# Feed-forward up products as four 128-row passes and a paired 64-row pass, and a reordered stage between the attentions

## The edit

In the stage between the attentions the parts of a step are put in another order on each engine, the transposes of `cx` move one step earlier, and the first of four rotations is taken ahead of the others on DVE and POOL. In the feed-forward, features 0 to 127 and 128 to 191 replace the two halves of 96. Features 128 to 191 stand twice on the partitions, so that high x high and low x high share one 128-row pass (`twices` with `gb`), and the remaining 64-row product of each of the two weights uses its own half of the rows. The value blocks have 17 columns (`VW`) in place of 32, and the load of ones and zeros (`vfill`) is a memset.

```diff
+VW = HD + 1
@@ project_qkv_1, sync
-        WLOADS = 9
+        WLOADS = 8
-            sp.dma_start(vst[:, :, :, :, :, HD:32].rearrange("p s r k j c -> p (s r k j) c"), hbm["vfill"]).then_inc(loaded_w, 16)
@@ gpsimd
+            nc.gpsimd.memset(vst[:, :, :, :, :, HD:VW], 1.0).then_inc(filled, 1)
+                if t.has(2):
+                    add_turned(t, [0])
                 if t.has(1):
                     (msq, rms)
                 if t.has(2):
+                    add_turned(t, range(1, GT))
@@ tensor: the new order of a step
+            def step(t):
+                if t.has(1):
+                    pe.wait_ge(c_out, 2 * (t.item(1) + 1))
+                if t.has(3):
+                    i, s = t.item(3), t.slot(3)
+                    for k in range(GT):
+                        pe.wait_ge(rotated, GT * i + k + 1)
+                        for a in range(4):
+                            mm = nc.tensor.transpose(tr[0:D2, a, k * P:k * P + P], rot[:, s, k, a * D2:a * D2 + D2], ident[:, :])
...
                 if t.has(1):
                     (8 products of cT and wp into pr)
...
+                if t.has(2):
+                    i, s = t.item(2), t.slot(2)
+                    pe.wait_ge(hn_done, GT * (i + 1))
+                    need(pe, lo_out, 4 * (i - 1) + 2)
+                    for h in range(2):
+                        turn(h, lambda k: hn[:, s, k, h * D2:h * D2 + D2], turned_h)
                     pe.wait_ge(h_out, 2 * (i + 1))
+                    project(t, range(GT - 1))
+                if t.has(0):
+                    i, s = t.item(0), t.slot(0)
+                    pe.wait_ge(loaded, 32 * (i + 1))
+                    need(pe, lo_out, 4 * (i - 2))
+                    for h in range(2):
+                        turn(2 + h, lambda k: cx[:, s, k, h * D2:h * D2 + D2], turned_c)
+                if t.has(2):
+                    project(t, [GT - 1])
@@ vector: lo (t.has(3)) first, then add, statistics, rope(t, [0]), y, rope(t, range(1, GT))
@@ feed_forward_1, tensor
-                        for w, b in ((w1, 0), (w3, 1)):
-                            products = [(x, y, a) for x, y in ((0, 0), (0, 1), (1, 0)) for a in range(2)]
-                            for x, y, a in products:
-                                mm = nc.tensor.matmul(up[:, 2 * (f % 2) + b, :], w[:, x, a, f * P:f * P + P], gT[:, y, a, :],
-                                                      start=((x, y, a) == products[0]), stop=((x, y, a) == products[-1]))
+                        columns = slice(f * P, f * P + P)
+                        for b in range(2):
+                            pairs = ((highs, gh), (highs, gl), (lows, gh), (twices, gb))
+                            for k, (w, right) in enumerate(pairs):
+                                nc.tensor.matmul(up[:, 2 * (f % 2) + b, :], w[:, b, columns], right[:, :], start=(k == 0), stop=False)
+                        for b, right in ((0, gb), (1, gz)):
+                            rows = slice(64 * b, 64 * b + 64)
+                            mm = nc.tensor.matmul(up[:, 2 * (f % 2) + b, :], rests[rows, columns], right[rows, :], start=False, stop=True)
@@ scalar
-                    for a in range(2):
-                        act.wait_ge(turned_g, 2 * i + a + 1)
-                        nc.scalar.activation(gT[:, 0, a, :], tr[0:D2, a, :], ACT.Copy, scale=ln[:, a:a + 1]).then_inc(g_hi, 1)
+                    act.wait_ge(turned_g, 2 * i + 1)
+                    nc.scalar.activation(gh[:, :], tr[:, 0, :], ACT.Copy, scale=ln[:, 0:1]).then_inc(g_hi, 1)
+                    act.wait_ge(turned_g, 2 * i + 2)
+                    nc.scalar.activation(gz[64:P, :], tr[64:P, 1, :], ACT.Copy, scale=ln[64:P, 1:2]).then_inc(g_hi, 1)
+                    nc.scalar.activation(gb[0:64, :], tr[0:64, 1, :], ACT.Copy, scale=ln[0:64, 1:2]).then_inc(g_hi, 1)
...
+                        act.wait_ge(gn_done, (GT + 1) * i + GT)
+                        nc.scalar.activation(gn[:, :, D:2 * P], gn[:, :, P:D], ACT.Copy).then_inc(gn_done, 1)
@@ vector: gl and the upper half of gb, each after the high part
@@ both attentions
+            nc.vector.memset(ps_o[:, :], 0.0).then_inc(built, 1)
-                            mm = nc.tensor.matmul(ps_o[g:g + 32, :], V[:, s, KT * a + kt, j, :], ...)
+                            mm = nc.tensor.matmul(ps_o[g:g + VW, :], V[:, s, KT * a + kt, j, :], ...)
```

More of the change, by code:

```diff
@@ L1043, in step @@
                             sp.dma_start(dst.rearrange("b f c h n -> c (b f h) n"), tile[:, s, 2 * a:2 * a + 2, :].bitcast(F32)).then_inc(stored_qkv, 16)
+                if t.has(1):
+                    i, s = t.item(1), t.slot(1)
+                    waits(sp, (loaded_w, 16 * WLOADS), (stored_y, 32 * i),
+                          (y_done, GT * (i + 1)))
+                    sp.dma_start(groups("t1")[bass.ds(i, 1)].rearrange("g p k c -> p (g k) c"), t1[:, s, :, :]).then_inc(stored_y, 16)
+                    sp.dma_start(groups("y")[bass.ds(i, 1)].rearrange("g p k c -> p (g k) c"), y[:, s, :, :]).then_inc(stored_y, 16)
             march(sp, step, n, depth, unroll)
@@ L1054, in _, with add_turned @@
             pool.wait_ge(filled, 2)
+            nc.gpsimd.memset(vst[:, :, :, :, :, HD:VW], 1.0).then_inc(filled, 1)
+            pool.wait_ge(filled, 3)
+            def add_turned(t, ks):
+                i, s = t.item(2), t.slot(2)
+                for k in ks:
+                    if k == 0:
+                        need(pool, turned_r, 4 * (i - 1))
+                    pool.wait_ge(roped, 2 * (GT * i + k + 1))
+                    need(pool, rotated, GT * i + k)
+                    nc.gpsimd.tensor_tensor(rot[:, s, k, :], r1[:, k % 2, :], r2[:, k % 2, :], ALU.add).then_inc(rotated, 1)
             def step(t):
@@ L1087, in turn, with project @@
                 mm.then_inc(done, 1)
-            def step(t):
[L1091 to L1097, removed]
-                if t.has(1):
[L1099 to L1104, removed]
+            def project(t, ks):
+                i = t.item(2)
+                for k in ks:
+                    need(pe, roped, 2 * (GT * i + k - 1))
+                    for h in range(2):
+                        mm = nc.tensor.matmul(out[:, k % 2, 0:2 * D], hT[:, h, k * P:k * P + P], wT[:, h, 0:2 * D], start=(h == 0), stop=(h == 1))
+                    mm.then_inc(out_ready, 1)
+                    need(pe, v_out, GT * i + k - 1)
+                    if t.has(1) and k == 0:
+                        pe.wait_ge(added, 2 * (t.item(1) + 1))
+                    for h in range(2):
+                        mm = nc.tensor.matmul(pr[:, k % 2, 0:D], hT[:, h, k * P:k * P + P], wT[:, h, 2 * D:3 * D], start=(h == 0), stop=(h == 1))
+                    mm.then_inc(out_ready, 1)
+            def step(t):
+                if t.has(1):
+                    pe.wait_ge(c_out, 2 * (t.item(1) + 1))
[5 more added lines that the diff above has]
+                            mm = nc.tensor.transpose(tr[0:D2, a, k * P:k * P + P], rot[:, s, k, a * D2:a * D2 + D2], ident[:, :])
+                            if k == GT - 1:
+                                mm.then_inc(turned_r, 1)
                 if t.has(1):
                     i = t.item(1)
-                    pe.wait_ge(c_out, 2 * (i + 1))
                     need(pe, added, 2 * i)
@@ L1115, in step @@
                             mm.then_inc(projected, 1)
[L1116 to L1125, removed]
-                if t.has(2):
-                    i = t.item(2)
-                    pe.wait_ge(h_out, 2 * (i + 1))
[L1129 to L1139, removed]
+                if t.has(2):
+                    i, s = t.item(2), t.slot(2)
+                    pe.wait_ge(hn_done, GT * (i + 1))
+                    need(pe, lo_out, 4 * (i - 1) + 2)
+                    for h in range(2):
+                        turn(h, lambda k: hn[:, s, k, h * D2:h * D2 + D2], turned_h)
+                    pe.wait_ge(h_out, 2 * (i + 1))
+                    project(t, range(GT - 1))
[3 more added lines that the diff above has]
+                    need(pe, lo_out, 4 * (i - 2))
+                    for h in range(2):
+                        turn(2 + h, lambda k: cx[:, s, k, h * D2:h * D2 + D2], turned_c)
+                if t.has(2):
+                    project(t, [GT - 1])
             march(pe, step, n, depth, unroll)
@@ L1145, in step @@
             def step(t):
[L1146 to L1157, removed]
                 if t.has(3):
@@ L1163, in step @@
                         nc.scalar.activation(hi[:, s, a, :], tr[0:D2, a, :], ACT.Copy, scale=1.0 if a < 2 else QSCALE).then_inc(hi_out, 1)
+                if t.has(2):
+                    i = t.item(2)
+                    need(act, out_ready, 2 * GT * i)
+                    for h in range(2):
+                        act.wait_ge(turned_h, 2 * i + h + 1)
+                        nc.scalar.activation(hT[:, h, :], tr[0:D2, h, :], ACT.Copy, scale=ln[:, h:h + 1]).then_inc(h_out, 1)
                 if t.has(1):
```

(83 more changed lines are left out.)

114 lines of the change are left out of this document (44 added, 70 removed).

## The computation

```python
hn = _rmsnorm(x, w_ln1)
q, k, v = hn @ w_q.T, hn @ w_k.T, hn @ w_v.T            # 192 -> 192 each, 12 heads of 16
q, k = _rope(q, cos, sin), _rope(k, cos, sin)
...
h = x + ctx @ w_o.T
g = _rmsnorm(h, w_ln2)
ffn = jax.nn.silu(g @ w_ffn_w1.T) * (g @ w_ffn_w3.T) @ w_ffn_w2.T    # 192 -> 768 -> 192
return h + ffn
```

## Where the time went without the edit

| what | value |
|---|---|
| median of 3 runs | 4030.32 us (4029.96 to 4038.77) |
| the profiled execution's own time | 4020.53 us |
| its span | 4018.9 us |
| TensorE (PE) busy | 3611.6 us, 90% |
| VectorE (DVE) / ScalarE (ACT) / GpSimd (POOL) busy | 57% / 45% / 20% |
| PE busy, stretch 1800 to 2050 us (stage between the attentions) | 39.3 to 41.3 us of each 50 |
| PE busy, stretch 2950 to 3400 us (feed-forward) | 46.9 to 48.8 us of each 50 |
| PE busy, stretch 2150 to 2900 us (second attention) | 738.24 of 750 us |
| DMA packets under 512 bytes, whole program | 45,574 |
| of these in the stretch 1705 to 1750 us | 12,725 |

### Its profile

The page is one execution under the profiler, slowest core; times in us unless marked ns, Lnnn a source line. Parts: engine busy times, 40 slices in busy tenths (PEclk is TensorE's granted clock), DMA queues, the critical chain, the costliest instruction groups (busy, mean ns, idle before and its releaser), DMA issues. The chain is left out here.

```text
span 4018.9 us, 79251 instructions
## 1 busy us (share of the span) xinstructions
PE 3611.6 (90%) x24886; PEld 2351.5 (59%) x24887; DVE 2289.5 (57%) x4740; ACT 1810.7 (45%) x3790; POOL 802.9 (20%) x636
## 2 busy tenths in 40 slices
PE   6979699999999999958769999999779999779994
PEld 3447355555555555546645555555468888656663
DVE  2333578887878787625557778777423333432232
ACT  1212166666666666633326666666533333102221
POOL 3000233333322333113320000000111111013331
PEclk9976699999999999979978999999889999869997
DMA  4534533333333333146652222222221111111114
GB/s 119 168 96 167 142 70 69 68 68 67 63 64 65 68 69 69 29 105 196 198 172 75 72 71 77 77 71 71 71 78 48 47 47 35 49 42 35 36 36 142
DMA packets 225596, 332.70 MB, mean 83 GB/s; under 512 B 45574, under 2 KB 154423, under 8 KB 220584
## 3 DMA queue, kind: packets, MB, share of 16 engines
q1 hardware_dynamic: 203606, 289.66, 28.7%
q0 software_dynamic: 13216, 29.74, 2.7%
q10 hardware_dynamic: 8680, 12.07, 1.0%
HBM read 190.88 MB, written 139.30 MB: 82 GB/s over the span
## 5 line engine op out<-in xcount | busy, mean ns | idle before, releaser
L690 DVE TENSOR_REDUCE a_Mh<-a_ring 128x1 f32<-128x512 f32 x1536 | 960.3, 682 | 247.2 <-PE a_ring L579 246.8
L653 ACT ACTIVATE a_W<-a_sc 128x512 f32<-128x512 f32 x1536 | 793.2, 611 | 492.7 <-PE a_sc L592 492.6
L579 PE MATMUL a_ring<-a_K,a_Qh 63*128 63x512 f32 x1536 | 629.5, 449 | 39.0 <-POOL a_Qh L535 35.4
L956 DVE TENSOR_REDUCE a_Mh<-a_ring 128x1 f32<-128x512 f32 (+3 forms) x1152 | 568.2, 551 | 136.5 <-PE a_ring L844 100.5
L917 ACT ACTIVATE a_W<-a_sc 128x512 f32<-128x512 f32 (+3 forms) x1152 | 507.8, 493 | 293.4 <-PE a_sc L861 278.9
L592 PE MATMUL a_sc<-a_Qh,a_K 64*128 64x512 f32 x1536 | 565.2, 418 | 3.8 <-DMA a_Qh<-a_Mt 1.1
L592 PE MATMUL a_sc<-a_Ql,a_K 64*128 64x512 f32 x1536 | 540.9, 401 | 0.0
L592 PE MATMUL a_sc<-a_Qh,a_E 64*128 64x512 f32 x1536 | 531.9, 395 | 0.0
L839 PE MATMUL a_ring<-a_K,a_A 48*128 48x512 f32 (+3 forms) x1152 | 436.0, 443 | 31.0 <-DMA a_K<-scratch_khi 26.2
L857 PE MATMUL a_sc<-a_A,a_K 49*128 49x512 f32 (+3 forms) x1152 | 403.3, 409 | 0.1
L592 PEld LDWEIGHTS a_sc<-a_Qh,a_K 64*128 64x128 f32 x1536 | 267.8, 186 | 215.2 <-issue 133.4
(11 more groups left out here) (231 smaller groups left out, 5091.9 us busy)
## 6 DMA issues: line engine op xcount, KB each, us to landing
a_X<-scratch_relw SPq DMA_DIRECT2D x96, 256.0 KB, 5.1
a_V<-scratch_v SPq DMA_DIRECT2D x96, 256.0 KB, 3.1
a_K<-scratch_khi SPq DMA_DIRECT2D x288, 64.0 KB, 2.5
scratch_v<-n_vst SPq DMA_DIRECT2D x8, 1536.0 KB, 6.5
scratch_relw<-rp_relw SPq DMA_DIRECT2D x3, 4096.0 KB, 11.7
scratch_relh<-rp_relh SPq DMA_DIRECT2D x3, 4096.0 KB, 11.7
a_X<-scratch_qT SPq DMA_DIRECT2D x96, 128.0 KB, 4.0
a_X<-scratch_relh SPq DMA_DIRECT2D x96, 128.0 KB, 4.4
```

Of the source, the lines that this page charges most:

```text
L579: nc.tensor.matmul(ring[:, b, :], Qh[rows, s, j, c * P:c * P + P], K[rows, s, j, :], start=True, stop=True).then_inc(max_ready, 1)
L653: nc.scalar.activation(W[:, kt % 2, a, j, 512 * h:512 * h + 512], sc[:, u % BANKS, :], ACT.Exp).then_inc(w_ready, 1)
L690: nc.vector.tensor_reduce(Mh[:, t.slot(d), j, c, a:a + 1], ring[:, bank, :], AX.X, ALU.max).then_inc(max_used, 1)
L956: nc.vector.tensor_reduce(Mh[:, t.slot(d), 1 - u % 2, c, o // 512:o // 512 + 1], ring[:, bank, 0:w], AX.X, ALU.max).then_inc(max_used, 1)
```

## A guess before measuring

Both stages were taken as bound by PE, the feed-forward almost wholly, the stage between the attentions with gaps. Terms 47 + 30 + 13 = 90 us less than 4030.3 gave 3,940 us, range 3,905 to 3,980.

## Timing with the edit

New time over old: 0.9846, so faster.

| what | before | changed |
|---|---|---|
| median, 4 runs each | 4030.14 us | 3968.62 us (3956.29 to 3978.42) |
| ratio to before, 95% interval | 1 | 0.9846 (0.9806 to 0.9886) |
| span of the profiled execution | 4018.9 us | 3976.3 us |

A forecast was written before the change was run, and what follows sets the result against it.

The forecast's parts named there:

- The feed-forward, forecast to give 47 us: Feed-forward: 66 us saved by fewer passes, less 11 us for PE waits and perhaps 8 us for copy and loads.
- A pair of 64-row passes costs one pass, so nine in place of twelve save 66 us.: Feed-forward: eight passes plus one pair replace twelve per block, 0.68 us less in each of 96 blocks, 66 us.
- The longer chain through ACT and DVE costs 0.7 us in each group, 11 us.: Feed-forward: ACT makes three high parts, not two, before DVE's last low part; 16 groups give back 11 us.
- The new order between the attentions is worth 30 us, and the fill load 13.: Between the attentions: rotation and cT waits nearly go, 21 us hT wait comes, net 36 cut to 30; no small-packet fill, 13.
- 17-column values change nothing.: Attentions: 17-column values change neither a pass's 512 columns nor what binds the attentions, so 0 us.
- Larger weight loads and the extra copy, perhaps 8 us.: Feed-forward: the extra copy into gn and larger weight loads at the start give back perhaps 8 us.
- The strongest way to the other side: Both stages: pair serializes, longer ACT chains and moved transposes stall PE 6 us per group; about 4,050 us; chance of slower 0.02.

## Looking back

### Why the time fell, and by less than forecast

The direction was right and the sum too large: 61.5 us were won, 90 forecast. The main cause of the gain is the new order of the stage between the attentions, which fell from 373.8 to 319.5 us in the profiled executions; in the six variants tried since, all with the new order, it took 318.1 to 319.5 us. That the gain lies there is measured; that the order made it is read from the waits that went, as no run put the old order or the old load back. The feed-forward, forecast to give 47 us, gave none: with the old feed-forward put back into the changed kernel the time was 3956.1 us (ratio 0.982, 0.977 to 0.987), against 3968.6 us (0.985, 0.981 to 0.989) with the new one. That the total still lay in the forecast range is in part luck: by the profiled executions, 55 us are missing in the feed-forward and its start (8 us longer, 47 shorter forecast) and 13 were lost in the second attention, against 11 more than forecast between the attentions and 9.5 us in parts that were not looked into (2.5 up to the end of the first attention, 7.0 behind the up products).

**"A pair of 64-row passes costs one pass, so nine in place of twelve save 66 us." This step failed.** The rows behind it came from an attention, where 64-row passes follow 64-row passes 0.23 us apart. Here each pair of the feed-forward's up products stands between 128-row passes. The trace shows it start 0.32 us after the pass ahead and the next pass 0.43 us after it, with the weights of both loaded only as they start; two ordinary passes take 0.46 us. At nearly the full clock (with PE's transposes of cx moved out of a stall that the next step tells of) the old passes took 485.9 us and the new ones 460.5 us, so the change of passes is worth 25.4 us. With the pair replaced by two zero-padded 128-row passes and the same move it was 448.7 us: full passes padded with zeros are the cheaper ones. The Trainium skill says, on the page "TensorEngine Tiling (Array Packing)", section "Key Properties", that a change of tiling mode drains TensorE; the 0.32 and 0.43 us agree with it in that each change costs time, and do not show what takes it.

**"The longer chain through ACT and DVE costs 0.7 us in each group, 11 us." The stall was found and over-sized; what the clock does at it was left out.** PE's idle time in the stretch of the up products grew from 19.0 to 25.5 us only. But the granted clock fell from 0.97 to 0.91, with 91 us at 1.2 GHz in place of 33. Of 14 stalls in the stretch, the clock fell at 8 before the change, mostly for 3.4 us, and at 13 after it, for 6.8 us each time. That the clock's loss hangs on this place is shown by moving the transposes of cx behind the down products, so that PE has work while ACT and DVE make the parts: the stretch fell by 59.5 us with the new passes (520.0 to 460.5); with the old passes and the same move it was 485.9 us, 31.8 us less than before the change (517.7), and both stood at a clock of 0.99. The stall and its clock thus cost the new passes 27.7 us more than the old ones: 4.6 in idle time and 23.1 in PE's busy time for the same products. That cancels the 25.4 us of the passes and leaves the 2.3 us by which the stretch grew. Per group it is the same: late in the stretch a group took 34.2 us from stall to stall in both kernels, with 25.4 / 16 = 1.6 us less work after the change and 3.4 us more at the half level, which cost 1.7 us. The Trainium skill's page "TensorE: Matmul & The Clock Gate", section "HAM oscillation — how this bites in real kernels", describes waits that throw the clock back in every round of a loop; the trace agrees, and here idle times of 1.25 and 0.33 us were followed by it in 13 of 14 groups.

Why the stays became longer is open. The longer stall does not explain it: with the pair made into two zero-padded 128-row passes and the same chain, PE idled for 29.8 us, and the clock fell at 10 stalls for only 3.4 us each. Nor does the form of the passes set how often it falls: with the old feed-forward in the changed kernel it fell at 13 of the 14, for 3.4 us each. Whether the idle time alone or also the sixteen transposes around it matter was not separated either.

**"The new order between the attentions is worth 30 us, and the fill load 13." Together 43, measured 54.3; the parts were off in both directions.** From the first to the last transposes of rotated values the stage took 244.6 us in place of 282.9, so the steady part gave 38.3. The waits on the rotation and on cT went as said, from 40.9 and 16.4 us to none and 6.4, and the new waits were 15.5 us for hT (21 forecast) and 8.1 us for POOL's additions. What the sum lacked is the clock: while PE worked in this stage it was granted 0.91 before (1746 to 2075 us) and 0.95 after (1737.5 to 2017 us), so 2 x 0.09 x 329 = 59 us at the half level became 2 x 0.05 x 279.5 = 28, worth up to 16 us; PE's busy time for the same products fell by 12.0 us. It also lacked the filling of the pipeline: from the first cx transposes to the first of the rotated values it took 30.7 us in place of 41.4. The load of 60-byte pieces was over-sized: without it, and with 433 small packets where there were 12,725, the wait for the first transposes fell from 22.7 to 16.4 us, 6.3 us in place of 13.

**"17-column values change nothing." This term may have failed too, by about 13 us in the profiled executions.** The second attention took 807.8 us in place of 794.9, all of it at its start, where PE, busy almost throughout, stayed at the half clock for 85 us in place of 35. With 32-column blocks put back it took 793.9 us, with 29 us at the half clock, while in the five other kernels tried, all with 17 columns and the same program up to there, it stood there for 50, 75, 75, 85 and 85 us. That points to the narrow blocks, but with two traces of the wide ones (29 and 35 us) and such a spread among the narrow ones it is not settled, and whether it is the columns or the changed timing stays open. The median barely moved with the wide blocks (3965.4 us against 3968.6).

**"Larger weight loads and the extra copy, perhaps 8 us."** The stretch from the second attention to the first up product grew from 54.2 to 60.2 us, and was 53.5 us with the old feed-forward: 6 us, near the 8 forecast.

The strongest way to the other side, a pair that serializes and stalls that take back everything, came half true: the pair kept its two passes together but not its price, and stall and clock did take back all that the feed-forward won. Its figures do not fit each other: 6 us in each of 16 groups of both stages are 192 us and would have ended at about 4,130 us, not 4,050.

### What to carry to other kernels

Take the price of a packed pass from a place where it has the same neighbours: between passes of another row count it pays for the change twice, and padding with zeros to the full height can be cheaper. Price a stall of TensorE by what the clock does at it as well as by its length; where a stage whose TensorE is 96% busy shows a granted clock below 1, look for an idle time of 1 to 2 us in each round and put independent products there before counting passes; here that gained 59.5 us of stretch where the packed passes alone had gained nothing. A reorder that removes waits in every round also fills and warms the stage sooner, and that belongs in its sum.

### What the hardware showed that was not expected

- Changing between 128-row and 64-row passes: starts 0.32 us and 0.43 us apart where like passes have 0.23 us, with the weight load held until the pass starts. Two full passes in place of the pair saved 11.8 us over 96 blocks.
- At idle times of 1.25 and 0.33 us, close together, the clock fell to 1.2 GHz in 13 of 14 groups, for 6.8 us each time; single idle times of 1.1 to 1.3 us before the change were passed at the full clock in 6 of 14. Before the change the stays were mostly of 3.4 us, and the longest idle time in the stretch (29.8 us, with full-row passes) went with stays of 3.4 us. The same products without the idle time ran at a mean clock of 0.99.
- At the start of the second attention PE was busy almost throughout at 1.2 GHz for up to 85 us before it was granted 2.4 GHz. It differs between kernels whose program up to there is the same: 50 us in one, 75 in two, 85 in three.
